# A selective scan with experts: first scan placed earlier, and the gate of z as one silu on ScalarE

## The edit

Half-scan 0 moves ahead of multiplication 9, behind an add of the initial states for the first block only; the add for the other three blocks follows the half-scan. Three of the four copies of delta (`keep`) go from VectorE to ScalarE. The pick of chunk 0 goes to bank 0, no longer waits for the evacuation of du, and stands before argument 9 on TensorE. The evacuation of the sums writes in another order of its axes. GpSimd no longer scales z nor multiplies the gate; it makes scale and shift, and ScalarE computes the gate with four silus after half-scan 9, with a table load ahead and one behind, in place of exp, log and exp.

```diff
-START_AFTER = 10
+FIRST_UNITS = 9
 AHEAD = 11
-START_LATE = ()
-GATE_AT = {18: 0, 22: 1, 29: 2}
+CATCH_UP = 3
+START_LATE = (2,)
+GATE_AT = {18: 0, 23: 1, 29: 2}
-DECAYS_FROM = 4
-Z_AFTER_HALF = {5: "exp_z", 8: "log_z", 10: "sigmoid_z"}
+DECAYS_FROM = 3
+SILU_AFTER_HALF = 9
-SUMS_AT = {0: UNITS - 2}
+KEEP_ON_ACT = {0: 1, 4: 2}
+KEEP_LAST_AFTER_SUMS = 6
+SUMS_AT = {0: 6}
+FIRST_STEPS = (
+    ("delta", 0), ("suffix", 0), ("mean", 0), ("du", 0), ("keep", 0),
+    ("delta", 1), ("suffix", 1), ("du", 1), ("multiply", 0), ("multiply", 1),
+    ("delta", 2), ("multiply", 2), ("suffix", 2), ("multiply", 3), ("du", 2), ("clear", 0), ("multiply", 4), ("multiply", 5),
+    ("delta", 3), ("multiply", 6), ("suffix", 3), ("clear", 1), ("multiply", 7), ("du", 3), ("multiply", 8),
+    ("start_first", 0),
+)
...
 def order_on_dve():
-    for c in range(NW):
...
-    yield "start", 0
-    yield from (("multiply", i) for i in range(START_AFTER, AHEAD))
+    yield from FIRST_STEPS
...
         yield from (("multiply", i) for i in range(first, middle))
+        if j == 0:
+            yield "start", 0
+            yield "clear", 2
...
 # order_on_act
+            if k in KEEP_ON_ACT:
+                yield "keep", KEEP_ON_ACT[k]
...
+            if k == KEEP_LAST_AFTER_SUMS:
+                yield "keep", NW - 1
...
-            if k + EXPS_AHEAD < len(LEADS):
-                yield "exp", k + EXPS_AHEAD
...
+            if k + EXPS_AHEAD < len(LEADS):
+                yield "exp", k + EXPS_AHEAD
...
 # order_on_pe
             yield "sum", m - 1
             yield "du", 3
+            yield "pick", 0
         yield "arg", 2 * m + 1
...
-PICK_BANKS = (4, 4, 4, 0)
+PICK_BANKS = (0, 4, 4, 0)
...
 # GpSimd
-                for c in range(NW):
-                    nc.gpsimd.tensor_scalar(z[:, c, 0:HALF], z[:, c, 0:HALF], z_mv[:, c, 0:1], z_rstd[:, c:c + 1], ALU.subtract, ALU.mult
-                                            ).then_inc(z_scaled, 1)
+                nc.gpsimd.tensor_tensor(z_shift[:], z_mv[:, :, 0], z_rstd[:], ALU.mult).then_inc(z_scale, 1)
+                pool.wait_ge(z_scale, 3)
+                nc.gpsimd.tensor_scalar(z_shift[:], z_shift[:], -1.0, None, ALU.mult).then_inc(z_scale, 1)
...
-                nc.gpsimd.tensor_tensor(z_gate[:], z_gate[:], z[:, :, 0:HALF], ALU.mult).then_inc(z_ready, 1)
...
 # ScalarE
+            def silu_z():
+
+                nc.scalar.preload_act_table_set("silu_and_others")
+                act.wait_ge(z_scale, 4)
+                for c in range(NW):
+                    nc.scalar.activation(z_gate[:, c], z[:, c, 0:HALF], ACT.Silu, scale=z_rstd[:, c:c + 1], bias=z_shift[:, c:c + 1]
+                                         ).then_inc(z_ready, 1)
+                nc.scalar.preload_act_table_set("natural_log_exp_and_others")
...
-                nc.scalar.activation(lead_sum[:, c % 2].rearrange("p (e g) -> p g e", g=GROUPS),
-                                     ps[:, LEAD_SUM_BANK, :].rearrange("p (g e) -> p g e", g=GROUPS),
+                nc.scalar.activation(lead_sum[:, c % 2].rearrange("p (e g) -> p e g", g=GROUPS),
+                                     ps[:, LEAD_SUM_BANK, :].rearrange("p (g e) -> p e g", g=GROUPS),
...
+            def keep_delta(c):
+                act.wait_ge(du_ready, c + 1)
+                nc.scalar.activation(dd[:, c, 1, 0], ps[:, DT_BANKS[c], HALF:L], ACT.Copy).then_inc(delta_kept, 1)
...
 # TensorE, pick_states
-                if c == 0:
-                    pe.wait_ge(dut_ready, NW)
-                else:
-                    pe.wait_ge(h0_ready, c)
+                if c >= 1:
+                    pe.wait_ge(h0_ready, started(c - 1))
```

More of the change, by code:

```diff
@@ L54 @@
 WEIGHED_ON_DVE = (5, 8, 15)
-START_AFTER = 10
+FIRST_UNITS = 9
 AHEAD = 11
-FASTER_FROM = 16
-START_LATE = ()
-GATE_AT = {18: 0, 22: 1, 29: 2}
+CATCH_UP = 3
+START_LATE = (2,)
+GATE_AT = {18: 0, 23: 1, 29: 2}
 AFTER_GATE_ON_ACT = {0: ("scan", 22), 1: ("scan", 27), 2: ("scan", 30)}
 EXPS_AHEAD, DECAYS_AHEAD = 3, 3
-DECAYS_FROM = 4
-Z_AFTER_HALF = {5: "exp_z", 8: "log_z", 10: "sigmoid_z"}
+DECAYS_FROM = 3
+SILU_AFTER_HALF = 9
 FOLD_FIRST_AT = 13
@@ L73 @@
 ROWS_FROM = 22
-FIRST_MULTIPLIES = {(1, "keep"): (0, 2), (2, "delta"): (2, 3), (2, "suffix"): (3, 4), (2, "du"): (4, 5), (2, "keep"): (5, 6),
-                    (3, "delta"): (6, 7), (3, "suffix"): (7, 8), (3, "du"): (8, 9), (3, "keep"): (9, START_AFTER)}
+FIRST_STEPS = (
[5 more added lines that the diff above has]
+)
 def units_until(j):
-    return min(len(LEADS), AHEAD + 2 * j + max(0, j - FASTER_FROM))
+    if j == 0:
+        return FIRST_UNITS
+    return min(len(LEADS), AHEAD + 2 * j - max(0, CATCH_UP - j))
 def order_on_dve():
-    for c in range(NW):
[L85 to L92, removed]
-    yield "start", 0
-    yield from (("multiply", i) for i in range(START_AFTER, AHEAD))
+    yield from FIRST_STEPS
     for j in range(N_BLOCKS):
@@ L157, in order_on_act @@
                 yield "row_sum", k - ROWS_FROM
-        if what == "scan" and k in Z_AFTER_HALF:
-            yield Z_AFTER_HALF[k], 0
+        if what == "scan" and k == SILU_AFTER_HALF:
+            yield "silu_z", 0
         if what in ("scan", "weigh"):
@@ L179, in order_on_pool @@
     yield from weighs(4, 6)
-    yield "gate", 0
     yield from outers(12, 13)
@@ L207, in order_on_pe @@
             yield "du", 3
+            yield "pick", 0
         yield "arg", 2 * m + 1
-        if m == per_chunk:
-            yield "pick", 0
-        else:
+        if m != per_chunk:
             yield "sum", m - 1
@@ L291, in conv_steps, with started @@
     return sum(e < TAPS - 1 for _, e in CONV_ORDER[:CONV_ORDER.index((c, d)) + 1])
+def started(c):
+    return c + 2
 def decay_before(h):
@@ L396, in mamba_moe_kernel @@
         z_rstd = sb("z_rstd", [P, NW])
+        z_shift = sb("z_shift", [P, NW])
         z_gate = sb("z_gate", [P, NW, HALF])
@@ L487, in mamba_moe_kernel @@
         z_step = sem("z_step")
-        z_act = sem("z_act")
-        z_scaled = sem("z_scaled")
         bt_ready = sem("bt_ready")
@@ L574, in _ @@
             sp.wait_ge(folded, 1)
-            sp.wait_ge(z_ready, 1)
+            sp.wait_ge(z_ready, NW)
             sp.dma_start(down_rows_in, down_rows[:, 0:NX]).then_inc(rows_loaded, DMA)
@@ L614, in _, with scale_of_z @@
             pool.wait_ge(act_consts, 2)
-            def scale_z():
+            def scale_of_z():
                 pool.wait_ge(z_step, NW + 1)
@@ L632, in centre_x @@
                                         ALU.subtract).then_inc(x_centred, 1)
-            def gate_z():
-                pool.wait_ge(z_act, 3)
-                pool.wait_ge(z_scaled, NW)
-                nc.gpsimd.tensor_tensor(z_gate[:], z_gate[:], z[:, :, 0:HALF], ALU.mult).then_inc(z_ready, 1)
             def make_diag_a(c):
@@ L647, in _ @@
             centre_x()
-            scale_z()
+            scale_of_z()
             def outer(j):
@@ L671, in _ @@
                     outer(k)
-                if what == "gate":
-                    gate_z()
                 if what == "weigh":
@@ L816, in _ @@
                     exp_unit(k)
[L817 to L822, removed]
+                if what == "silu_z":
+                    silu_z()
                 if what == "sums":
                     evacuate_lead_sum(k)
+                if what == "keep" and k > 0:
+                    keep_delta(k)
                 if what == "decay":
@@ L906, in make_du, with keep_first_delta @@
                 nc.vector.tensor_tensor(du(c), in_halves(ps[:, DT_BANKS[c], :]), in_halves(u[:, c]), ALU.mult).then_inc(du_ready, 1)
-            def keep_delta(c):
-                nc.vector.tensor_copy(dd[:, c, 1, 0], ps[:, DT_BANKS[c], HALF:L]).then_inc(delta_kept, 1)
+            def keep_first_delta():
+                nc.vector.tensor_copy(dd[:, 0, 1, 0], ps[:, DT_BANKS[0], HALF:L]).then_inc(delta_kept, 1)
             dve.wait_ge(bt_done, 1)
@@ L933, in multiply_unit, with start_states @@
                                         ALU.mult).then_inc(lead_ready, 1)
-            def start_states(c):
+            def start_states(c, first, last):
                 dve.wait_ge(picked, c + 1)
-                dve.wait_ge(outer_ready, BLOCKS * (c + 1))
-                nc.vector.tensor_tensor(first_of_states(c), ps[:, PICK_BANKS[c], HALF:HALF + NS].rearrange("p (j s) -> p j s", s=OWN),
-                                        first_of_states(c), ALU.add).then_inc(h0_ready, 1)
+                dve.wait_ge(outer_ready, BLOCKS * c + last)
+                at_start = first_of_states(c)[:, first:last]
+                picks = ps[:, PICK_BANKS[c], HALF:HALF + NS].rearrange("p (j s) -> p j s", s=OWN)
+                nc.vector.tensor_tensor(at_start, picks[:, first:last], at_start, ALU.add).then_inc(h0_ready, 1)
             def half_states(h):
@@ L945, in scan_half @@
                 j = h // HALVES
-                dve.wait_ge(h0_ready, j // BLOCKS + 1)
```

(15 more changed lines are left out.)

## What the kernel has to compute

```python
# hidden_states = ctx, z = layernorm(x); B=4 rows of L=512, DM=512 channels, 16 states
x = in_proj(hidden_states)
u = silu(causal_conv(x) + conv_b)
dt_lo, Bm, Cm = split(x_proj(u))
delta = softplus(dt_proj(dt_lo) + dt_proj_b)
A = -exp(A_log)
def step(state, xs):
    d_t, B_t, C_t, u_t = xs
    state = state * exp(d_t[..., None] * A) + (d_t * u_t)[..., None] * B_t[:, None, :]
    return state, einsum('ben,bn->be', state, C_t)
y = scan(step) + D * u
y = y * silu(z)
x = x + tanh(g_xattn) * y
# then: out = x + tanh(g_ffn) * (8 experts of width 128, top 2, and a shared one, gelu, on layernorm(x))
```

## The kernel as it stood

| | |
|---|---|
| median of 3 runs | 136.42 us (136.0 to 136.47) |
| the profiled execution | 136.57 us, span of its slowest core 134.8 us |
| spans of the 8 cores | 133.2 to 134.8 us |
| PE, DVE, ACT, POOL busy | 119.3, 109.4, 83.4, 103.8 us |

### Its profile

The page is one execution under the profiler, slowest core; times in us unless marked ns, Lnnn a source line. Parts: engine busy times, 40 slices in busy tenths (PEclk is TensorE's granted clock), DMA queues, the critical chain, the costliest instruction groups (busy, mean ns, idle before and its releaser), DMA issues.

```text
span 134.8 us, 2229 instructions; the slowest of 8 cores (133.2 to 134.8 us)
## 1 busy us (share of the span) xinstructions
PE 119.3 (88%) x732; PEld 65.6 (49%) x732; DVE 109.4 (81%) x187; ACT 83.4 (62%) x173; POOL 103.8 (77%) x77
## 2 busy tenths in 40 slices
PE   6989989879959998987579995899999999999990
PEld 6544844424426342441125423479688698344430
DVE  6029985999950999999999999969896269999942
ACT  3157666987581699999977196695997126360010
POOL 5899999989999998999999999988980024670000
PEclk9999999999995999999999999999999999999999
DMA  4999813399967325569844069300000000000004
GB/s 100 188 251 305 310 63 29 136 161 205 335 175 257 68 44 91 120 219 253 351 115 78 0 233 340 134 0 0 5 0 0 0 0 7 0 0 0 0 0 156
DMA packets 5775, 15.94 MB, mean 118 GB/s; under 512 B 586, under 2 KB 1514, under 8 KB 5124
## 3 DMA queue, kind: packets, MB, share of 16 engines
q1 hardware_dynamic: 5764, 15.80, 42.0%
HBM read 11.05 MB, written 0.56 MB: 86 GB/s over the span
## 4 chain that ended last, share of the span: by engine, by line
PE 60%; DVE 16%; ACT 9%; issue 8%; DMA 4%; SPq 1%; DVEq 0%; ACTq 0%
PE ps L1335 11%; PE ps L1285 11%; PE ps L1173 10%; DVE lead L930 6%; PE ps L1231 6%; PE ps L1116 5%; ACT ps L782 4%; DMA home<-in_ctxT 4%; DVE home L949 3%; PE ps L1136 3%; PE ps L1189 3%; PE ps L1202 2%; ACT ps L767 2%; DVE ps L949 2%; PE ps L1221 2%
## 5 line engine op out<-in xcount | busy, mean ns | idle before, releaser
L1173 PE MATMUL ps<-diag_a,suffix 128*128 128x512 f32 x64 | 35.1, 650 | 2.8 <-DVE lead L930 1.9
L782 ACT ACTIVATE ps<-dd_own,home 128x255 f32<-128x255 f32 x64 | 27.9, 468 | 3.6 <-DVE home L949 1.8
L659 POOL TENSOR_TENSOR home<-dd_own,b_own 128x1024 f32<-128x1024 f32 x12 | 27.9, 2353 | 0.4 <-DMA dd_own<-dd 0.4
L767 ACT ACTIVATE ps<-ps 128x512 f32<-128x512 f32 x32 | 18.6, 584 | 12.5 <-PE ps L1173 12.4
L667 POOL TENSOR_TENSOR home<-home,c_own 128x1024 f32<-128x1024 f32 x10 | 23.5, 2353 | 1.4 <-DVE home L949 1.4
L930 DVE TENSOR_TENSOR lead<-ps,du_t 128x512 f32<-128x512 f32 x32 | 21.5, 676 | 3.4 <-ACT ps L767 3.3
L949 DVE TENSOR_TENSOR_SCAN home<-ps,home 128x512 f32<-128x512 f32 x20 | 24.2, 1213 | 0.0
L1285 PE MATMUL ps<-x,w_down 128*128 128x256 f32 x72 | 17.8, 387 | 0.9 <-DVE lead L930 0.7
L1173 PEld LDWEIGHTS ps<-diag_a,suffix 128*128 128x128 f32 x64 | 10.7, 198 | 13.0 <-issue 12.3
L1335 PE MATMUL ps<-w_up,diag_a 128*128 128x512 f32 x36 | 16.0, 593 | 0.0
L1285 PEld LDWEIGHTS ps<-x,w_down 128*128 128x128 f32 x72 | 13.0, 190 | 3.6 <-issue 2.2
(11 more groups left out here) (138 smaller groups left out, 176.6 us busy)
## 6 DMA issues: line engine op xcount, KB each, us to landing
dd_own<-dd SPq DMA_DIRECT2D x16, 256.0 KB, 4.6
w_down<-in_down_w SPq DMA_DIRECT2D x2, 1152.0 KB, 11.1
home<-in_down_rows SPq DMA_DIRECT2D x1, 2048.0 KB, 9.4
w_up<-in_up_w SPq DMA_DIRECT2D x1, 1280.0 KB
z<-in_xz SPq DMA_DIRECT2D x1, 1024.0 KB, 11.6
w_up<-in_up_w SPq DMA_DIRECT2D x1, 1024.0 KB
home<-in_ctxT SPq DMA_DIRECT2D x2, 256.0 KB, 4.2
x<-in_xT SPq DMA_DIRECT2D x1, 512.0 KB, 7.8
```

The costliest lines, as they stand in the source:

```text
L659: nc.gpsimd.tensor_tensor(block_states(j).rearrange("p (s l) -> p s l", l=HALF), dd_own[:, j % DD_RING, 1, None, :].broadcast_to([P, OWN, ...
L767: nc.scalar.activation(bank, bank, ACT.Exp).then_inc(lead_exp, 1)
L782: nc.scalar.activation(decay_bank(h)[:, k * HALF + 1:(k + 1) * HALF], dd_own[:, j % DD_RING, 0, 1:HALF], ACT.Exp, scale=a_own[:, j, s:s + ...
L1173: nc.tensor.matmul(ps[:, bank, :], suffix[:, c, t * P:(t + 1) * P], diag_a[:, c, g * GROUP:(g + 1) * GROUP, :].rearrange("p n e -> p (n e) ...
```

## On the chip

Run time went down by 1.2%.

The changed kernel takes 134.8 us, the kernel before 136.44 us (medians of 4 runs each). The ratio is 0.9879, 95% interval 0.9847 to 0.9912: 1.6 us faster, where 3.9 us were forecast, and outside the stated range (131.2 to 134.6 us). One of the four runs had a disturbed core and is left out of the ratio.

The account below looks back on a forecast made before the run. VectorE was taken to set the pace from first scan to last gate, with GpSimd and ScalarE capping the gain. The sum was 136.4 - 3.0 - 1.2 + 0.5 - 0.2 = 132.5 us, range 131.2 to 134.6 us.

Parts of the forecast that it names:

- waits at the start: VectorE before the first half-scan: most of 3.7 us of waiting given back, say 3 us.
- three copies moved off VectorE: Three copies of 0.41 us go from VectorE to ScalarE: 1.2 us more gained.
- a better evacuation of the sums: Evacuation of the sums in a better order: 0.2 us gained.
- the new gate of z: On ScalarE, four silus and two table loads replace three passes over z; with the added copies, 0.5 us lost.
- ScalarE's busy share: ScalarE at half-scan 9: busy 14.7 of 16 us, named as a cap on the gain.
- the lump: Four silus and two table loads in one piece on ScalarE, replacing three passes over z; part of 0.5 us lost.
- the wait of 2.34 us: VectorE, after a short add before the first half-scan, waits for one more exponential, its argument computed at clock 0.57.
- the scaling of z: On GpSimd ahead of the first outer product: removing it gains nothing, as the DMA of du still releases that product.
- the removed product of 2.34 us: On GpSimd: removing it helps; with small holes closed, the last weighting can come some 4 us sooner.
- The strongest way to the other side: Decays and exponentials held back 3 us, ScalarE the limit for another 2 us: about 137.3 us; slower by over 0.5%, chance 0.06.
- the compressed start: The earlier, tighter start makes ScalarE the limit for another 2 us, within the case ending at about 137.3 us.
- the folds, down projections and tail: After VectorE's last scan: they follow in order as it comes about 4.2 us sooner.

## Review

### Why the gain was less than half of the forecast

The forecast was 3.9 us of gain: 3.0 us from waits at the start, 1.2 us from three copies moved off VectorE, 0.2 us from a better evacuation of the sums, and 0.5 us lost to the new gate of z. Measured were 1.6 us. On the slowest cores the start gave 4.01 us for the 4.4 us of the first three terms, the new gate took 2.13 us for the 0.5 us, and 0.2 us more is lost behind half-scan 18 and outside the span.

**Main cause, and the step that failed: the 0.5 us for the new gate of z. It takes ScalarE away for 4.69 us at one stretch (59.41 to 64.10 us), 2.56 us of it in two table loads of 1.28 us.** VectorE loses 0.50 us before half-scan 13 and 0.70 us before half-scan 15 on every core, and 0.93 us more before half-scan 18 where the granted clock falls behind it: 2.13 us on the slowest core. As changed, the kernel took 0.9879 of the time before. With the old gate put back into the new order it took 0.9705, and VectorE no longer waited there. With the loads left out and four exponentials in place of the silus it took 0.969. So by the ratios the gate costs 1.7 to 1.9% of 136.4 us, some 2.4 to 2.6 us, and against a second timing of the changed kernel, at 0.9847, 1.9 to 2.1 us. The times themselves, 134.8 us and 133.26 us, are only 1.5 us apart; they come from different sets of runs. The gate's cost is thus 1.5 to 2.6 us, three to five times the 0.5 us. The forecast had the mechanism and the place, but no working for the size: it named ScalarE's busy share and the lump, and not how long the engine is away at one stretch. The three passes of before (1.06, 1.14 and 1.05 us) stand apart, with exponentials and decays between them, and cost VectorE no wait.

**The fall of the clock moved.** The forecast counted the wait of 2.34 us, at a granted clock of 0.57, as a hole that the new order closes. It closed it. But cores whose clock did not fall waited only 1.39 us there, and counted from an equal start the new order gave them 2.68 us by half-scan 6, against 3.87 us on the slowest core. So about 1.2 us of the gain was the clock, and it is kept only if the clock does not fall again later. In the changed kernel TensorE waits 1.58, 1.09, 0.79 and 1.42 us while ScalarE is away and just behind it, and on five of eight cores the clock is then 0.86 over 64 to 76 us (0.50 for 3.4 us of it), which costs another 0.93 us. A clock of 0.5 in a slice of the page is the lower of the two levels, 1.2 GHz of 2.4. The first two of these gaps stand in the kernel before too, and every core's clock was at 1.00 behind them; the new part is 0.27 us more in the third and the whole fourth. With matmuls on ones in all four the clock stayed at 1.00 on all cores; without them it fell on four of eight. With the old gate in the new order the fourth gap is gone, the clock was 0.997 or more on every core, and the kernel took 133.26 us against 137.36 us. Why some cores fall and others with the same gaps do not stays open.

**The new order by itself: right in size, on the slowest core.** Letting the pick go without the evacuation of du, an add for one block, three copies of 0.41 us moved away, and the evacuation of the sums in another order were forecast at 4.4 us together. With the old gate they took 4.1 us off the kernel's time. Of that only some 2.5 us is there on cores whose clock never fell (spans of 133.2 to 133.8 us before, 130.8 to 131.5 us with the old gate); the rest is the fall of the clock no longer lengthening the slowest core. The evacuation fell from 1.09 to 0.60 us. No run took these parts one from another.

**GpSimd: half right.** That the scaling of z gains nothing was right: the first outer product starts at 29.43 us after 4.42 us of idling, 29.59 us before. That the removed product of 2.34 us helps did not show: kernels with and without it differ by 0.2 us, less than their cores do.

**The strongest way to the other side** was named as the lump holding back decays and exponentials by 3 us, and the compressed start making ScalarE the limit for another 2 us, at 137.3 us. The first was real and its size lay between the forecast's 0.5 us and the 3 us. The second did not happen: with the old gate in the new order VectorE has no wait between half-scans 11 and 17. The new gate in the old order took 1.0239 of the time before.

**The end.** The forecast let the folds, down projections and tail follow VectorE's last half-scan. They do not. That half-scan starts 2.62 us sooner (98.92 against 101.54 us), but the span shrinks by 1.8 us. TensorE is busy 18.00 of 18.00 us between 86 and 104 us in both kernels, and enters that stretch behind the last multiplication, which starts at 83.23 us against 85.09 us: 1.86 us. The rest of VectorE's lead is waited off before the last gate, 3.38 us where it was 2.62 us. In the profiled runs of all seven, kernels and experiments, on every core, the span ends 49.7 to 50.2 us after that multiplication starts. So the start of the last multiplication, and not of the last scan, tells the time.

### What to carry to other kernels

On an engine that feeds others, price an insertion by the longest time it is away at one stretch, against what the others have in store, and not by its busy total; a table switch in mid-stream is paid twice, going and coming back. A dip of the clock on the path is no fixed hole: look at the cores that don't have it to see what the rest is worth, counting from a step that both share. Then ask which gaps on TensorE the change adds to those that were there. When two changes come together, time each alone: here one was worth 4 us and the other cost about 2.

### What the runs showed of the hardware that was not expected

- A table load costs its 1.28 us and no more: the load at 59.41 us begins 0.02 us after the decay ahead of it ends (58.53 + 0.86), and the first silu begins at 60.71 us. The Trainium skill, "ScalarE: Activation LUTs", section "What ACT_TABLE_LOAD costs", has 1283 ns for the load, which agrees, and 1380 ns of drain with each switch, which this trace does not show; the measurement decides.
- TensorE's gaps of 1.58, 1.09 and 0.52 us within 6 us left its granted clock at 1.00 on all eight cores of the kernel before. With 0.79 us for the 0.52 us and a fourth gap of 1.42 us it fell to half on five of eight cores that ran the same program, and 14 idle matmuls in the gaps kept it up on all eight.
- Copying 128x512 from PSUM with the stride on the side that is read took 0.60 us, with the stride on the side that is written 1.09 us.
